# A two-layer vision tower on eight cores: waits carried by instructions, fewer fillers, a pause in the weight loads

**Profiler page.** One profiled execution on the slowest core, in us unless ns is written; L12 is line 12 of the kernel. 1 busy time (PEld: TensorE's weight loads), 2 busy tenths in 40 slices (PEclk: granted clock), 3 DMA queues, 4 the chain that ended last, 5 costly groups with the idle time before them and its releaser, 6 DMA issues.

```text
span 115.4 us, 4009 instructions; the slowest of 8 cores (113.3 to 115.4 us)
## 1 busy us (share of the span) xinstructions
PE 104.0 (90%) x1574; PEld 93.4 (81%) x1574; DVE 42.0 (36%) x142; ACT 52.8 (46%) x156; POOL 8.0 (7%) x22
## 2 busy tenths in 40 slices
PE   4997899999957998899999999879999998999991
PEld 4997698889946988788987889669887985999970
DVE  5703232644724404241054411426546716022211
ACT  5001754766945612613035267363617896082710
POOL 7801000050000110000000000030000000000000
PEclk9999999958998599999999999999999999999999
DMA  2999999999999950003229999999300000000000
GB/s 28 262 213 243 350 316 334 340 332 227 254 232 250 405 206 6 6 6 101 29 61 313 292 313 324 324 324 366 151 0 0 6 9 0 6 6 6 0 6 19
DMA packets 7115, 19.23 MB, mean 167 GB/s; under 512 B 1333, under 2 KB 2776, under 8 KB 7098
## 3 DMA queue, kind: packets, MB, share of 16 engines
q1 hardware_dynamic: 6738, 18.91, 54.6%
q10 hardware_dynamic: 360, 0.07, 0.3%
HBM read 18.63 MB, written 0.35 MB: 165 GB/s over the span
## 4 chain that ended last, share of the span: by engine, by line
PE 71%; DMA 10%; DVE 7%; issue 6%; ACT 1%; SPq 1%; ACTq 1%; DVEq 0%
PE bank L374 11%; DMA place_embed<-in_embed 6%; PE bank L766 6%; PE bank L402 5%; PE bank L779 5%; PE bank L454 4%; PE bank L759 3%; PE bank L407 3%; PE bank L549 2%; DMA rel_by_distance<-place_attn 2%; PE bank L782 2%; PE bank L405 2%; PE bank L388 2%; PE bank L813 2%; PE bank L442 2%
## 5 line engine op out<-in xcount | busy, mean ns | idle before, releaser
L374 PE MATMUL bank<-ones 128*128 128x128 f32 x224 | 32.8, 295 | 1.5 <-DVE ones L1054 1.5
L374 PEld LDWEIGHTS bank<-ones 128*128 128x128 f32 x224 | 29.5, 205 | 2.0 <-issue 1.7
L824 ACT ACT_TABLE_LOAD x14 | 18.0, 1283 | 1.6 <-DVE ones L1054 1.4
L976 ACT ACTIVATE up<-bank,const 128x72 f32<-128x72 f32 x48 | 10.9, 333 | 6.5 <-PE bank L766 6.5
L402 PE MATMUL bank<-xR,up 128*64 128x144 f32 x68 | 8.3, 328 | 0.0
L779 PE MATMUL bank<-up,down 128*64 128x72 f32 x168 | 8.1, 226 | 0.2 <-DVE up L1266 0.2
L1266 DVE TENSOR_TENSOR up<-up,bank 128x432 f32<-128x432 f32 x7 | 4.0, 602 | 11.7 <-ACT up L976 8.2
L893 ACT ACTIVATE place_hidden<-bank,const 128x72 f32<-128x72 f32 x17 | 5.6, 327 | 5.2 <-PE bank L407 4.9
L407 PE MATMUL bank<-xA,up 128*64 128x72 f32 x68 | 6.0, 250 | 1.8 <-issue 1.8
L779 PEld LDWEIGHTS bank<-up,down 128*64 128x64 f32 x168 | 7.1, 137 | 0.5 <-issue 0.5
L766 PE MATMUL bank<-xA,up 128*64 128x72 f32 x192 | 6.9, 228 | 0.0
(11 more groups left out here) (248 smaller groups left out, 159.6 us busy)
## 6 DMA issues: line engine op xcount, KB each, us to landing
up<-in_up SPq DMA_DIRECT2D x13, 576.0 KB, 11.3
down<-in_down SPq DMA_DIRECT2D x10, 576.0 KB, 14.3
place_embed<-in_embed SPq DMA_DIRECT2D x3, 320.0 KB, 5.2
wB<-in_wB SPq DMA_DIRECT2D x2, 384.0 KB
wB<-in_wB SPq DMA_DIRECT2D x2, 288.0 KB
wC<-in_wC SPq DMA_DIRECT2D x2, 288.0 KB
down<-in_down SPq DMA_DIRECT2D x1, 480.0 KB, 17.5
wA<-in_wA SPq DMA_DIRECT2D x1, 432.0 KB, 8.7
```

Source lines behind the costliest of these rows:

```text
L374: mm(b[:, 0:128], ones[:, :], ones[:, :], start=True, stop=True)
L824: activation(warm[:, warmed[0]:warmed[0] + 1], ones[:, 0:1], f)
L976: last = activation(hg[:, e, m], b[:, o:o + T], ACT.Gelu, bias=c_("up1_bias")[:, e * M1 + m:e * M1 + m + 1])
```

**Starting point.**

| what | before |
| --- | --- |
| median of 3 runs | 118.63 us (117.39 to 119.25) |
| profiled execution, its own time | 117.42 us |
| its span, slowest core (core 7) | 115.4 us (all cores 113.3 to 115.4) |
| busy share of PE / DVE / ACT / POOL | 90% / 36% / 46% / 7% |
| mean granted clock, core 7 / lowest and highest core | 0.970 / 0.970, 1.000 |
| weights read, mean rate over the span | 18.63 MB, 165 GB/s |

**Task.**

```python
h = tok(x, W)                                   # patches [16,36,768] @ [768,192]
h = h + L0_attn(layernorm(h))                   # gelu(q) @ gelu(k^T v * scale), 12 heads, projection
h = h + L0_ffn(layernorm(h))                    # softmax router, 4 of 8 groups, 4 of 16 experts, HID 128,
                                                # silu(x Wu + bu) * (x Wg + bg) * w, @ Wd, plus a shared expert
h = h + L1_attn(layernorm(h))                   # rmsnorm, 8 heads, relative-position scores, softmax, wo,
                                                # then rmsnorm, w1, gelu, w2, two residuals
h = h + L1_ffn(layernorm(h))                    # layernorm, 12-head softmax attention, residual, layernorm,
                                                # top 2 of 8 experts, gelu(x W1 + b1) @ W2, HID 768
```

**Change tried.** Waits ride on the consuming instruction (`wait_op`) in place of a `wait_ge` before it; waits known to be met already (a free bank, `pads`, `spread_filled`) stand ahead of the one that matters, and some that another wait implies are gone. The two square roots of a layer norm with a skip signal separately, and the reciprocal is split to match. `WARM` shrinks from 115 fillers run to 90. SyncE waits until group 1 of the first layer's experts has been read out of its bank before it issues the down weights and all that follows; the down weights have a semaphore for each of their three parts, the bias tables one each; only one expert of the last layer is loaded early. The queries of the last attention fill two banks and are copied in two parts.

```diff
-EARLY_EXPERTS = 2
+EARLY_EXPERTS = 1
+RESUME_GROUP = 1
+DOWN_LOADS = [(0, 5), (5, 11), (11, 17)]
-WARM = {"start": 12, "embed": 3, "norm0": 7, "columns0": 1, "kv0": 1, "o0": 4, "proj0": 2, "norm1": 1, "centred1": 2, "gate0": 2, "norm2": 8, "columns2": 3,
-        "k1": 4, "s1": 18, "p1": 4, "av1": 2, "o1": 2, "norm3": 6, "f1": 3, "f2": 2, "norm4": 8, "columns4": 3, "s2": 5,
-        "p2": 4, "av2": 2, "o2": 2, "norm5": 4, "centred5": 2, "gate1": 3}
+WARM = {"start": 12, "embed": 3, "norm0": 6, "columns0": 1, "kv0": 1, "o0": 3, "proj0": 1, "norm1": 1, "centred1": 1, "norm2": 7, "columns2": 2,
+        "k1": 3, "s1": 15, "p1": 3, "av1": 1, "o1": 1, "norm3": 4, "f1": 2, "f2": 1, "norm4": 7, "columns4": 2, "s2": 4,
+        "p2": 3, "av2": 1, "o2": 1, "norm5": 3, "centred5": 1}
...
+        def when(ins, name, n=1):
+            return ins.wait_op(sem(name), n, "sem-ge")
+        def when_full(ins, key):
+            b, n = uses[key]
+            return ins.wait_op(bank_full[b], n + 1, "sem-ge")
+        def when_read_out(ins, key):
+            b, n = uses[key]
+            return ins.wait_op(bank_free[b], n + 1, "sem-ge")
...
-            for at, end in ((0, 6), (6, 12), (12, X0)):
-                load(sp, "down0", down0[:, at:end], a["down0"][:, at:end])
+            read(sp, ("hid0", RESUME_GROUP))
+            for j, (at, end) in enumerate(DOWN_LOADS):
+                load(sp, f"down0_{j}", down0[:, at:end], a["down0"][:, at:end])
...
-            await_read_out(pe, ("h", 0))
-            mm(b[:, 0:D], ident, h[:, :], start=True, stop=False)
+            when_read_out(mm(b[:, 0:D], ident, h[:, :], start=True, stop=False), ("h", 0))
...
-            for c in (1, 0):
-                b = fill(pe, ("k2", c))
-                full(feature_major(b[0:C, 0:T], wC, QK2 + D + c * C, C, xT[:, 4]), ("k2", c))
-            b = fill(pe, ("q2",))
-            for c in range(2):
-                last = feature_major(b[0:C, c * T:(c + 1) * T], wC, QK2 + c * C, C, xT[:, 4])
-            full(last, ("q2",))
+            kb = [fill(pe, ("k2", c)) for c in range(2)]
+            qb = [fill(pe, ("q2", 0)), bank[uses[("q2", 1)][0]]]
+            for c in (1, 0):
+                full(feature_major(kb[c][0:C, 0:T], wC, QK2 + D + c * C, C, xT[:, 4], columns=4 if c else None), ("k2", c))
+            for c in range(2):
+                full(feature_major(qb[c][0:C, 0:T], wC, QK2 + c * C, C, xT[:, 4]), ("q2", c))
...
-                    activation(std[:, 0:1], mv[:, 1:2], ACT.Sqrt, scale=1.0 + EPS, bias=eps[:, 1:2])
-                    ins = activation(std[:, 1:2], mv[:, 1:2], ACT.Sqrt, bias=eps[:, 0:1])
+                    when(activation(std[:, 0:1], mv[:, 1:2], ACT.Sqrt, scale=1.0 + EPS, bias=eps[:, 1:2]),
+                         "moments_done", n + 1).then_inc(sem("std_done"), 1)
+                    activation(std[:, 1:2], mv[:, 1:2], ACT.Sqrt, bias=eps[:, 0:1]).then_inc(sem("skip_std_done"), 1)
...
-            def link(ins):
-                step[0] += 1
-                ins.then_inc(sem("dve_step"), 1)
-                dve.wait_ge(sem("dve_step"), step[0])
+            def step_of(ins):
+                step[0] += 1
+                return ins.then_inc(sem("dve_step"), 1)
+            def after_step(ins):
+                return when(ins, "dve_step", step[0])
...
-                link(nc.vector.bn_stats(stats[:, :], src))
-                ins = nc.vector.bn_aggr(mv[:, :], stats[:, :])
+                step_of(when_full(nc.vector.bn_stats(stats[:, :], src), key))
+                ins = after_step(nc.vector.bn_aggr(mv[:, :], stats[:, :]))
...
-                dve.wait_ge(sem("std_done"), n + 1)
-                k = 2 if kind == "ln+norm" else 1
-                link(nc.vector.reciprocal(rstd[:, 0:k], std[:, 0:k]))
-                ts(by_image(diag[:, :]), real(ident), rstd[:, 0:1], None, ALU.mult).then_inc(sem("diag_done"), 1)
+                step_of(when(nc.vector.reciprocal(rstd[:, 0:1], std[:, 0:1]), "std_done", n + 1))
+                after_step(ts(by_image(diag[:, :]), real(ident), rstd[:, 0:1], None, ALU.mult)).then_inc(sem("diag_done"), 1)
```

More of the change, by code:

```diff
@@ L401, in hidden_pair @@
                 for r in sides:
-                    mm(b[r, at:at + 2 * T].rearrange("p (k i t) -> p k i t", k=2, t=TOK), wr[:, r], blocks,
-                       start=first, stop=False, skip_group_check=True)
+                    ins = mm(b[r, at:at + 2 * T].rearrange("p (k i t) -> p k i t", k=2, t=TOK), wr[:, r], blocks,
+                             start=first, stop=False, skip_group_check=True)
+                    if columns is not None and r.start == 0:
+                        when_read_out(ins, ("xT", columns, 1))
                 for r in sides:
-                    mm(by_image(b[r, at:at + T]), wa[:, r], x, start=False, stop=False, skip_group_check=True)
+                    ins = mm(by_image(b[r, at:at + T]), wa[:, r], x, start=False, stop=False, skip_group_check=True)
+                    if columns is not None and r.start == 0:
+                        when_read_out(ins, ("xT", columns, 0))
                 for r in sides:
@@ L443, in projection @@
                                   start=c == 0, stop=c == 1, skip_group_check=True)
+                        if columns is not None and r.start == 0:
+                            when_read_out(last, ("xT", columns, c))
                 return last
@@ L449, in feature_major_nobias, with token_major @@
                 return last
-            def token_major(o, src, w, at, n, bias, start=True):
+            def token_major(o, src, w, at, n, bias, start=True, columns=None):
                 for c in range(2):
@@ L477, in _ @@
             loaded(pe, "wA")
[L478 to L481, removed]
+            kb, vb, b = (fill(pe, key) for key in (("k0",), ("v0",), ("q0",)))
+            full(token_major(kb, xT[:, 0], wA, QKV0 + D, D, False, columns=("xT", 0)), ("k0",))
+            full(token_major(vb, xT[:, 0], wA, QKV0 + 2 * D, D, False), ("v0",))
             for c in range(2):
@@ L485, in _ @@
             keep_warm(("kTv", 0), "kv0")
-            await_read_out(pe, ("k0",))
+            kTv = [fill(pe, ("kTv", i)) for i in range(IMG)]
             await_read_out(pe, ("v0",))
             for i in range(IMG):
-                b = fill(pe, ("kTv", i))
                 rows = slice(i * SLOT, i * SLOT + TOK)
                 for c in range(2):
-                    last = mm(b[0:C, c * C:(c + 1) * C], kv0[rows, c * C:(c + 1) * C],
+                    last = mm(kTv[i][0:C, c * C:(c + 1) * C], kv0[rows, c * C:(c + 1) * C],
                               kv0[rows, D + c * C:D + (c + 1) * C], start=True, stop=True)
+                    if i == 0 and c == 0:
+                        when_read_out(last, ("k0",))
                 full(last, ("kTv", i))
             b = fill(pe, ("h", 1))
-            await_read_out(pe, ("h", 0))
-            mm(b[:, 0:D], ident, h[:, :], start=True, stop=False)
+            when_read_out(mm(b[:, 0:D], ident, h[:, :], start=True, stop=False), ("h", 0))
             keep_warm(("o0", 0), "o0")
+            b = [fill(pe, ("o0", c)) for c in range(2)]
             await_read_out(pe, ("q0",))
[L500 to L506, removed]
+            for i in range(IMG):
+                for c in range(2):
+                    last = mm(b[c][0:C, i * TOK:(i + 1) * TOK], gkv[:, i, c, :], gq[:, c, i * TOK:(i + 1) * TOK],
+                              start=True, stop=True, skip_group_check=True)
+                    if c == 0:
+                        when(last, "kv_masked", i + 1)
+                    if i == IMG - 1:
+                        full(last, ("o0", c))
             keep_warm(("gate", 0), "proj0")
             loaded(pe, "wA_out")
-            for c in range(2):
-                await_read_out(pe, ("o0", c))
-            full(token_major(bank[uses[("h", 1)][0]], oT[:, 0], wA, PROJ0, D, True, start=False), ("h", 1))
+            full(token_major(bank[uses[("h", 1)][0]], oT[:, 0], wA, PROJ0, D, True, start=False, columns=("o0",)), ("h", 1))
             loaded(pe, "pos")
@@ L527, in _ @@
             base = fill(pe, ("base", 0))
-            await_read_out(pe, ("h", 1))
-            mm(base[:, 0:D], ident, h[:, :], start=True, stop=False)
-            await_columns(1)
+            when_read_out(mm(base[:, 0:D], ident, h[:, :], start=True, stop=False), ("h", 1))
             def hidden0(g, count=3, at=0):
@@ L548, in down0_ @@
                         for r in sides:
-                            mm(y[r, 0:T], down0[:, e, r], a0[:, e, :], start=e == 0, stop=False, skip_group_check=True)
+                            ins = mm(y[r, 0:T], down0[:, e, r], a0[:, e, :], start=e == 0, stop=False, skip_group_check=True)
+                            if r.start == 0 and e == 0:
+                                when(ins, "act0_ready", 1)
+                            elif r.start == 0 and e == experts[0]:
+                                when_read_out(ins, ("share0", share))
```

(112 more changed lines are left out.)

414 lines of the change are left out of this document (204 added, 210 removed), and 2 rows, old and new, of the table order.

**After the run.** The edit saved 7.5% of the run time.

| what | before | after |
| --- | --- | --- |
| median | 118.1 us (117.39 to 119.25, 4 runs) | 109.34 us (108.47 to 110.75, 4 runs) |
| ratio after / before, 95% interval | | 0.925 (0.912 to 0.939) |
| profiled execution | 117.42 us | 108.47 us |
| span, slowest core; all cores | 115.4; 113.3 to 115.4 us | 106.5; 99.9 to 106.5 us |

The kernel is 7.5% faster, 8.8 us between the medians. The forecast was 112.6 us with 110.0 to 116.4 as its range: the side was right, the size too small by a third.

A forecast was written before the change was run, and what follows sets the result against it. The prediction took a serial chain on every core, 71% held by PE, as the bound. From 118.6 us it took 3.0 (waits), 0.4 (square roots), 1.5 (fillers) and 1.1 (pause), giving 112.6 us, between 110.0 and 116.4.

The forecast's parts named there:

- The term for the waits: Across the chain, carrying waits on their consumers saves 3.0 us and splitting the square roots 0.4 us.
- the 1.8 us stop: In the first expert stage PE stood still for 1.80 us, perhaps from instructions arriving late behind weight traffic.
- two square roots: In norms 2 and 4, splitting takes the second root, 0.20 us, off the path: 0.4 us.
- The halving: Of about 5 us of issue time left in the chain, half was taken as saved, with wait instructions: 3.0 us.
- the two banks: Last attention's queries in separate banks release the first score half earlier, under 0.3 us, left out of the sum.
- The term for the fillers: Across the chain, 25 fewer fillers, worth 5.5 us at 0.22 us each, were counted as 1.5 us saved.
- where one goes the data soon binds: On the chain, a removed filler soon leaves PE waiting for data, so 1.5 us was taken instead of 5.5.
- The term for the pause: In the first expert stage, pausing weight traffic may remove a stall and clock loss of 2.6 us, counted at 1.1 us.
- the delayed weights still came ahead of need: Down and second-layer weights start later but in time, with almost no traffic for some 8 us before second-layer scores.
- The risk named on the other side: Thinner fillers let the clock fall to 1.2 GHz for some 6 us more of the chain, costing 3 us.

**Why the forecast had the side right and the size too small.**

**The main cause.** The kernel is faster because the results that TensorE waits for reach it earlier: waits ride on the instructions that need them, waits already met stand ahead, the square root that only the skip needs is off the path, the queries are read out by halves, and the first attention's product starts when one image's k^T v is ready instead of both images'. In the six stages that no load touches these took 6.0 of 51.87 us (45.84 us with the pause and the old fillers). Without the pause and with one early expert the same waits, under the old fillers, left the kernel at 113.13 us, 0.964 of the kernel before (0.945 to 0.983); with the pause added it is 0.948 (0.934 to 0.963), with fewer fillers too 0.925 (0.912 to 0.939); neighbouring intervals overlap. How the 6.0 us divide among the waits and the steps beside them was measured only for VectorE's own links, 1.1 us.

**The term for the waits failed: 3.4 us forecast, 6.0 measured.** The forecast took the issue time in the chain, 6% of the span, left out the 1.8 us stop, and assumed that half of the rest goes, plus 0.4 us for two square roots. The halving is the step that failed: nearly all of it went. From norm 4 to norm 5 the chain held 1.67 us of issue in 14.3 us before (core 7), and 0.11 us in 12.2 us with the waits changed and the old fillers (core 7). Over the six local stages it held, median of the cores, 4.1 us of issue and 0.4 us of wait instructions before, and 0.2 us then; the fillers on it grew from 12.6 to 19.9 us, as TensorE no longer waited there for the data. Pieces of that chain in the kernel before, core 7 (start, us, what):

```profile
71.45 0.03 issue
71.48 0.02 DVEq L1000
71.50 0.04 issue
...
73.07 0.25 issue
...
76.50 0.35 issue
```

The first three are a link of VectorE: the statistics step was followed 0.11 us after its end, and is now followed after 0.03 us; undoing only these links, 42 waits, cost 1.14 us over the six stages. The other two stand before matmuls: on the chain, TensorE started 0.14 to 0.35 us after the last result of another engine at all such steps but one, where up to three wait instructions stood in a row, against 0.04 us where the wait is carried. The square roots were sized about right at 0.20 us each: with two of them the diagonal was ready 1.85 and 1.98 us after the statistics began, with one 1.67 us (core 7), so 0.18 and 0.31 us each. And the second attention's scores waited for the queries. The timeline before, core 7, and then with the change but the old fillers, core 7:

```profile
74.56 1.55 PE L434 MATMUL bank<-xT,wC 96*96 96x72 f32 x16
...
76.20 0.29 ACT L954 ACTIVATE q<-bank 96x144 f32<-96x144 f32 x1 [0.79 <-PE bank L434]
...
76.85 0.77 PE L724 MATMUL bank<-place_act,q 96*64 96x216 f32 x6 [0.74 <-ACT q L954]
```

```profile
66.38 1.50 PE L453 MATMUL bank<-xT,wC 96*96 96x72 f32 x16
...
67.58 0.57 ACT L980 ACTIVATE q<-bank 96x72 f32<-96x72 f32 x2 [0.45 <-PE bank L453]
67.96 0.59 PEld L745 LDWEIGHTS bank<-place_act,q 96*64 96x64 f32 x8 [0.22 <-ACT q L980]
67.99 0.95 PE L745 MATMUL bank<-place_act,q 96*64 96x216 f32 x8
```

From the first projection to the first score it was 2.29 us and is 1.61 us: 0.68 us in one place, with the carried waits, where the forecast left out the two banks as worth under 0.3. The share of the banks alone was not measured. The Trainium skill, page "Perfetto Trace Analysis", section "Per-engine timelines", has a sequencer-only instruction hold the sequencer until its semaphore update is pushed, while a VectorE or ScalarE instruction is decoded first and waits in a queue beside its engine. By that rule a carried wait hides the decoding; this trace agrees, with 0.11 us against 0.03 us at the same link.

**The term for the fillers: 1.5 us forecast, 2.2 us in the stages, about 3 us in the time, and only together with the waits.** The forecast took fillers and waits as terms to be added. They aren't. With the fillers cut alone the kernel took 1.007 of the time before (0.996 to 1.017) in its fastest executions and more in the others: before norm 4's matmul TensorE merely idled 0.77 us in place of 0.56. With the fillers put back into the changed kernel it took 112.4 us against 109.34. In these traces TensorE starts when the later of two is through, its fillers or the data, and only after the waits had been shortened were the fillers the later. The forecast's "where one goes the data soon binds" was right of the kernel before, where the data bound at once, and undercounted the kernel after.

**The term for the pause: 1.1 us forecast, nothing that the time shows.** Its mechanism was partly right: the stop of 1.4 to 2.5 us in the middle of the expert stage is gone on all eight cores with the pause. Without it the changed kernel took 109.82 us, 0.925 of the time before with an interval of 0.913 to 0.937, and with it 0.925. The forecast said that the delayed weights still came ahead of need, and here that step failed: TensorE idled 0.77 to 3.5 us for the bias table of the first experts, and the clock fell behind that wait as it had behind the stop (0.81 over 3.2 us on the slowest core, 0.75 before). Where the wait was short the pause did pay: on the core with 1.0 us of it the expert stage took 16.2 us, on the one with 3.5 us 20.3 us; without the pause the eight cores took 18.6 to 20.8 us. With the old fillers the stage was 2.1 us shorter with the pause than without it (17.72 against 19.78 us). No run loads the bias table ahead of the pause, so what the pause is worth without that wait stays open.

**The risk named on the other side, a lower clock for lack of fillers,** did come where the fillers were cut alone: mean clock by core 0.928 to 0.982 in its profiled execution of 122.56 us, and eight of ten executions at 121 us or more. It did not in the profiled execution of the changed kernel (0.982 to 1.000). That its shorter waits leave TensorE less idle with fewer fillers is the likely reason, from the 0.77 us against no idle time at norm 4.

**What to carry to other kernels.**

Put a filler cut behind a cut of the waits, and judge both by the idle time before the instruction that the filler leads up to: if TensorE idles there, fewer fillers gave nothing here and cost clock. Cost a separate wait by the whole gap from the releaser's end to the consumer's start, for each wait in the row, and not by half of the "issue" share of the chain: here nearly all of it went. A transfer held back must be followed to its own consumer: here a small table of the delayed group, on seven of eight cores, and not the large weights, set when TensorE went on.

**What the runs showed of the hardware.**

The stop in the expert stage is best explained by late instructions. It stands at the same instruction of TensorE on all eight cores before, and without the pause both stops stand at fixed instructions. Each ends 1.3 to 1.8 us after the end of a packet of 16 KiB on an instruction queue, which took 1.0 to 1.4 us. In the kernel before that packet came at 30.0 to 32.3 us, in the kernel after, around the time that the weights are held back, at 23.7 to 26.8 us. The packet itself is no faster there: 1.25 us before (core 7) and 1.28 us after (core 5). What differs is when it comes. 0.6 us around the start of such a packet, from 31.9 us before (core 7) and from 25.5 us after (core 5), in the view of the transfers (packets, MB, share of the engines):

```profile
q1 hardware_dynamic: 82, 0.13, 106.8%
q8 instruction: 1, 0.02, 13.0%
```

```profile
DMA packets 1, 0.02 MB, mean 27 GB/s; under 512 B 0, under 2 KB 0, under 8 KB 0
...
q8 instruction: 1, 0.02, 13.4%
```

The one shares its window with 82 weight packets, the other has its window to itself. The Trainium skill, page "Runtime: NRT & Kernel Launch", section "Instruction fetch mechanics", states that instructions are fetched in blocks of 16 KiB over a queue of the sequencer's own and that crossing a block is "mostly hidden"; the size agrees with the packets here, and if the stops are such crossings, they were not hidden under full weight traffic: 0.9 to 3.8 us each without the pause. That the packet's delay causes the stop was argued from the two traces and from the run without the pause, not isolated by a run of its own.

Most local stages repeat to 0.01 us between most cores, and between programs that share waits and fillers (norm 4 to norm 5: 11.97 us in all three with the new waits and the old fillers), while whole times of one kernel spread by 1 to 8 us. With whole times that overlap, such stages still told a difference of 0.1 us apart.
